# First loads in the order of need, and routing of 30 of 32 token tiles moved into the schedule, with the expert weights loaded in pieces

## Chip, cores and metric

One core of a Trainium2 chip runs the whole program. The metric is the device time of one execution in microseconds (us). A change of 1% of this kernel's time is 10.8 us.

## The reference, cut to what matters

```python
# x: (4, 1024, 256), ctx: (4, 154, 256); all fp32
x = x + cross_attention(layernorm(x), ctx)              # 16 heads of 16
h = layernorm(x)
def ffn(h):                                             # the block added to x at the end
    a = rmsnorm(h) * ln1_w
    q, k, v = a @ Wq + bq, a @ Wk + bk, a @ Wv + bv     # 16 query heads, 4 key heads, rope, rmsnorm
    out = causal_attention(q, k, v)
    out = out * sigmoid(out @ Wg + bg)
    y = h + out @ Wo + bo
    h2 = rmsnorm(y) * ln2_w
    top1 = argmax(h2 @ Wr + br)                         # one of 8 experts per token
    u1, u2 = split(h2 @ W1[top1] + b1[top1])            # W1: (8, 256, 1024)
    return y + (u1 * sigmoid(u2)) @ W2[top1] + b2[top1] # W2: (8, 512, 256)
x = x + ffn(h)
```

## The kernel before

The 4096 tokens are 32 tiles of 128 (T = 32, tile X = 8 * batch + k). Three stages follow each other.

**Start.** SyncE's queue (SP) loads context, weights, biases and the first x tiles; ScalarE (ACT) issues the 20 loads of the list `small`, one after the other, ahead of its first computation. The keys and values of the context are made, and `setup_step` scales and centres the weights of the second layernorm (`scale`, `sums`, `centre`).

**Attention, 32 tiles.** `work()` lists every step with engine, planned length, planned time and needs, and `Plan` turns that into a fixed order of steps for each engine, once, when the program is built. On the chip each engine runs its list in order and waits on semaphores; the planned lengths have no effect except through the order. The names: `q_hi` and `split` make the bf16 parts of the queries, `turn_q`, `turn_k`, `turn_qs` are transposing DMAs on SP, `row`, `max`, `shift`, `spread`, `key`, `exp_key`, `o`, `o_copy`, `on` are the cross attention of one tile, `scores`, `exp`, `mask`, `values`, `flush`, `so_turn`, `s_on`, `gate`, `gt`, `wo`, `x2`, `h2` the causal attention and what follows it. `h2` also makes the tile's logits; `store_base` and `store_h2` write the tile's rows into the DRAM table `rows_dram`. The bias table b12 (8 DMAs, `load_biases`) is issued by ACT and W1 of the even experts (`load_even`) too; W1 of the odd experts and all of W2 are issued by SP behind the last `store_h2`, since their room in SBUF is lent to attention.

**Routing and experts.** Behind `h2` of tile 31, VectorE (DVE) chooses the experts of all 32 tiles, TensorE (PE) sums ranks with a triangular matrix, DVE works out each token's place, writes one-hot rows (`row_hot`, `tile_hot`, `token`), and PE turns them into token numbers per expert tile (L918). From `idx` on, 39 expert tiles run: GpSimd (POOL) gathers 128 rows, PE turns them (L731), multiplies by W1 (L940) and W2 (L951), DVE and ACT do what lies between, POOL scatters.

A helper `own.link(...)` makes DVE wait for its own last instruction by semaphore.

Of the kernel before, what the change touches and what calls it, by code (L numbers as in the profile page):

```python
# [13 lines left out]
P = 128  # L14
# [28 lines left out]
N_QS = 3  # L43
LEAD = 4
# [11 lines left out]
def work():  # L56
# [10 lines left out]
    def ctx_of(b):  # L67
# [107 lines left out]
    add(DVE, 2500, 9, ("scale", 0, 0, 0), x("spread", 0))  # L175
# [6 lines left out]
    add(ACTE, 400, X_BATCH * 4 + 30, ("load_biases", 0, 0, 0), x("keys", T - 1))  # L182
    before = {}
# [57 lines left out]
def build(nc, a, out):  # L241
    ctx = ExitStack()
    with ctx:
# [47 lines left out]
        def room(n_words):  # L291
# [91 lines left out]
        total, cum = over(ra, T), over(rb, T)  # L383
# [8 lines left out]
        taken_by = sb("taken_by", [P, MT])  # L392
# [36 lines left out]
        s_w = sem("s_w")  # L429
        s_big = sem("s_big")  # L430
# [35 lines left out]
        which_f = rows_w1[RS:P, 4096:4096 + H * (P + KR)]  # L466
# [51 lines left out]
        def _(sp):  # L518
# [21 lines left out]
            for j in range(3, ST):  # L540
                load_x(0, j)
# [985 lines left out]
```

## Time and profile before

| what | us |
|---|---|
| median of 3 runs | 1079.43 |
| the 3 runs | 1079.43, 1079.25, 1085.1 |
| the profiled execution | 1081.88 |
| its span | 1080.1 |
| granted TensorE clock, mean | 0.949 of full |

The profiled execution took 1.8 us more than its span, and 2.45 us more than the median. In every timeline, times count from the start of the span; "idle before" names what the engine's wait ended with, and a source line L912 or so is a line of the kernel before. A clock of 1.00 is 2.4 GHz and 0.50 is 1.2 GHz.

### The profile page before, as it was taken

To read this page: it belongs to the slowest core of one execution; us is meant where nothing else is said; L and a number is where in the kernel's file an instruction comes from. 1 tells how busy PE (TensorE), PEld (TensorE's weight loads), DVE (VectorE), ACT (ScalarE), POOL (GpSimd) and SP (SyncE) were. 2 spreads that over 40 slices of the span, in tenths; PEclk is the share of its full clock that TensorE was granted. 3 is DMA by queue.
4 is the path that set the end of the run, shared out by engine and by line. 5 is a ranking of instruction groups with operands and counts; after the bars stand their busy time and mean duration, and the time that the engine had idled before them with its cause. 6 is when DMAs were issued, how large, how long until landed. Compare 5 with 4: busy or idle time off the path is not lost. (4 is left out here: it accounts for less than half of the span.)

```text
span 1080.1 us, 21304 instructions
## 1 busy us (share of the span) xinstructions
PE 942.6 (87%) x6758; PEld 529.5 (49%) x6759; DVE 706.4 (65%) x1850; ACT 588.0 (54%) x817; POOL 545.4 (51%) x760
## 2 busy tenths in 40 slices
PE   3677899899998999999899999899753999999995
PEld 2454455454455555555455545453221565666663
DVE  2768798778788987778887878675026344444442
ACT  1344566677766777766787777567641222222220
POOL 3146656565576666576566646566110244344341
PEclk9698899999999999999999999899885999999998
DMA  8422425434354424424343434642609122222210
GB/s 222 84 59 50 98 52 102 75 65 91 67 88 83 95 48 92 84 49 85 61 88 79 77 69 91 147 104 50 214 24 327 49 66 70 68 63 68 73 63 30
DMA packets 194168, 93.74 MB, mean 87 GB/s; under 512 B 158048, under 2 KB 187104, under 8 KB 194048
## 3 DMA queue, kind: packets, MB, share of 16 engines
q1 hardware_dynamic: 181600, 65.86, 28.9%
q0 software_dynamic: 4992, 15.34, 4.5%
q10 hardware_dynamic: 7488, 11.40, 3.4%
q8 instruction: 50, 0.82, 0.3%
q14 instruction: 38, 0.31, 0.1%
HBM read 41.07 MB, written 13.76 MB: 51 GB/s over the span
## 5 line engine op out<-in xcount | busy, mean ns | idle before, releaser
L1000 ACT ACTIVATE E<-ps_u 128x1024 f32<-128x1024 f32 (+1 forms) x384 | 370.5, 988 | 108.3 <-PE ps_u L854 59.0
L869 PE MATMUL ps_o<-E,Va 128*32 128x512 f32 x1152 | 154.9, 609 | 22.3 <-ACT E L1000 15.1
L1208 DVE TENSOR_REDUCE mx<-ps_m 128x3 f32<-128x462 f32 x192 | 109.9, 580 | 52.7 <-PE ps_m L786 51.0
L940 PE MATMUL ps_u<-W,E 128*128 x312 | 142.3, 600 | 0.6 <-DVE E L1417 0.6
L736 PE MATMUL ps_m<-b 128*128 128x256 f32 (+1 forms) x384 | 123.8, 447 | 8.6 <-DVE b L1339 4.0
L854 PE MATMUL ps_u<-W 97*128 97x512 bf16 x396 | 119.5, 389 | 3.9 <-issue 1.9
L615 POOL TENSOR_TENSOR h_rs<-safe_h_rs,minus_half 128x20 f32<-128x20 f32 x32 | 117.3, 3665 | 2.7
L985 ACT ACTIVATE ps_u<-b 128x1024 f32 x39 | 40.0, 1028 | 122.1 <-DVE E L1428 95.0
L662 POOL TENSOR_SCALAR_AFFINE_SELECT E<-E 128x1024 f32<-128x1024 f32 x64 | 73.9, 1156 | 60.7 <-ACT E L1000 60.4
L736 PEld LDWEIGHTS ps_m<-b 128*128 128x128 f32 x384 | 70.3, 197 | 41.6 <-issue 11.1
L940 PEld LDWEIGHTS ps_u<-W,E 128*128 128x128 f32 x312 | 57.0, 193 | 58.0 <-issue 58.0
L786 PE MATMUL ps_m<-Kx,W 96*128 96x154 bf16 x512 | 67.3, 239 | 19.0 <-issue 11.3
L985 ACT ACTIVATE b<-ps_m 128x256 f32<-128x256 f32 (+1 forms) x96 | 43.6, 454 | 59.9 <-PE ps_m L820 48.9
L951 PE MATMUL ps_m<-W,E 128*128 x312 | 73.9, 380 | 0.9 <-DVE E L1432 0.9
L786 PEld LDWEIGHTS ps_m<-Kx,W 96*128 96x128 bf16 x512 | 41.0, 100 | 58.8 <-issue 29.5
L1417 DVE COPY E<-ps_m 128x256 f32<-128x256 f32 x39 | 16.6, 424 | 73.2 <-PE ps_m L731 73.2
L1110 ACT ACTIVATE E<-ps_u 128x512 f32<-128x512 f32 x39 | 23.3, 597 | 69.9 <-PE ps_u L940 69.9
L951 PEld LDWEIGHTS ps_m<-W,E 128*128 128x128 f32 x312 | 56.4, 191 | 7.6 <-issue 1.6
L854 PEld LDWEIGHTS ps_u<-W 97*128 97x128 bf16 x396 | 32.3, 99 | 51.9 <-issue 31.3
L869 PEld LDWEIGHTS ps_o<-E,Va 128*32 128x32 f32 x1152 | 24.1, 108 | 67.6 <-issue 63.8
L691 POOL DMA_INDIRECT out<-E,idx_out x39 | 39.4, 1009 | 33.0 <-POOL idx_out L671 33.0
L854 PE MATMUL ps_u<-Qs,W 97*128 97x512 bf16 x180 | 54.0, 383 | 1.7 <-ACT E L1000 1.6
(198 smaller groups left out, 1706.5 us busy)
## 6 DMA issues: line engine op xcount, KB each, us to landing
b<-in_b ACTq DMA_DIRECT2D x8, 640.0 KB, 10.4
W<-in_x SPq DMA_DIRECT2D x32, 128.0 KB, 2.9
b<-in_xT SPq DMA_DIRECT2D x32, 128.0 KB, 2.6
token_rows<-base SPq DMA_DIRECT2D x32, 128.0 KB, 1.7
token_rows<-h SPq DMA_DIRECT2D x32, 128.0 KB, 2.0
W<-in_L_ffn_W ACTq DMA_DIRECT2D x8, 512.0 KB, 4.2
W<-in_L_ffn_W SPq DMA_DIRECT2D x4, 1024.0 KB, 9.7
W<-in_L_ffn_W SPq DMA_DIRECT2D x8, 512.0 KB, 10.9
```

Source lines behind the costliest of these rows:

```text
L615: pool.tensor_tensor(dst, safe[done][:, 0:w], minus_half[:, 0:w], ALU.pow).then_inc(ev(done), 1)
L662: pool.affine_select(out=e3, in_=e3, compare_op=ALU.is_ge, fill=0.0, base=0, pattern=[[0, 1024 // P], [1, P]], channel_multiplier=-1).then ...
L691: pool.indirect_dma_start(out=out, out_offset=bass.IndirectOffsetOnAxis(ap=idx_out[i][:], axis=0), in_=yr[i], in_offset=None).then_inc(s_y ...
L736: mm = pe.matmul(dst, xT_[:, k * P:(k + 1) * P], w[:, k], start=(k == 0), stop=(k == 1), skip_group_check=True)
L786: mm = pe.matmul(dst[:, (h % 3) * C:(h % 3 + 1) * C], q[0:RS, h], Kb[0:RS, h, 0:C], start=True, stop=True, skip_group_check=True)
L854: mm = pe.matmul(dst[:, (g % 2) * 512:(g % 2) * 512 + 512], Kst[0:RS + 1, b % 2, g, i * P:(i + 1) * P], Qs[Y % N_QS][0:RS + 1, HQ * g:HQ * ...
L869: mm = pe.matmul(ps_o[32 * g:32 * g + 32, :], Va[b % 2][:, i, g], E[e][:, (g % 2) * 512:(g % 2) * 512 + 512], start=(r == FIRST[n]), stop= ...
L940: mm = pe.matmul(dst, xT[i][:, k * P:(k + 1) * P], w, start=False, stop=(k == 1), skip_group_check=True)
L951: mm = pe.matmul(ps_m[2][:, 0:D], actT[:, k * P:(k + 1) * P], w, start=(k == 0), stop=(k == 3))
L985: return act.activation(dst, src, ACT.Copy, scale=scale)
L1000: act.activation(E[e][:, 0:width], ps_u[i][:, 0:width], ACT.Exp).then_inc(rd, 1)
L1208: dve.tensor_reduce(out=mx[:, 3 * c:3 * c + n], in_=src, axis=AX.X, op=ALU.max).then_inc(rd, 1)
```

## The change

**First loads.** `small` keeps nine loads, and ACT issues them only when `s_first` (SP's first biases and weights) has landed. Eleven loads form the list `later`, issued by ACT behind the third exponential of tile 0. The head mask comes as bf16 straight into `Kx` (it came as fp32 and was cast by DVE). `scale` goes from DVE to ACT. For the first batch the high parts of the keys and the copies into `Kx` go from ACT to DVE. SP issues x tiles 3 to 7 one by one behind `turn_q`.

**Routing.** `LATE` is 30. Choosing, ranks and places of tiles 0 to 29 and their one-hot rows (`choose`, `seen`, `ranks`, `places`, six `hots` of five tiles) become steps of the plan beside tiles 30 and 31. Behind the last `h2` only two tiles are left of these, then the experts' offsets, the tile one-hots and the token numbers. A tile now has two row one-hots of 128 x 128, so PE has 64 matmuls of 39 columns for the token numbers where it had 32 of 117. The matmuls that set PSUM's bits (`bits_set`) move ahead of the last ranks and are fp32 (identf, E[3]) where they were bf16.

**Weights.** SP issues W1 of the odd experts in halves and W2 per expert from the last `turn_qs` on, each as soon as its room is free; W1 halves 1 and 3 and W2 of expert 7 stay behind the last `store_h2`.

```diff
+LATE = T - 2
@@ work()
+            if b: (k_hi on ACTE, k_parts on DVE, as before)
+            else:
+                add(DVE, 1950, at + 1 + 2 * n, c("k_parts", n), c("kv_read"), c("kT", 0) if n else None)
-            add(ACTE, (1700, 560)[n], at + 2.5 + 2 * n, c("Kx", n), c("kT", n), ...
+            add(*((ACTE, (1700, 560)[n]) if b else (DVE, (1220, 370)[n])), at + 2.5 + 2 * n, c("Kx", n), c("kT", n), ...
-    add(DVE, 2500, 9, ("scale", 0, 0, 0), x("spread", 0))
+    add(ACTE, 2500, 7, ("scale", 0, 0, 0), x("q_hi", 1))
+    end = X_BATCH * 4 + 25
+    add(DVE, 2300, end, one("choose"), x("h2", LATE - 1), x("keys", T - 1), x("prep", T - 1))
+    add(DVE, 1200, end, one("seen"), one("choose"))
+    add(PE, 900, end, one("ranks"), one("seen"), take=M)
+    add(DVE, 2000, end, one("places"), one("ranks"), free=[one("ranks")])
+    for c in range(LATE // 5):
+        add(DVE, 2000, end, one("hots", c), one("places"), ...)
+    for e in range(4):
+        add(SP, 60, X_BATCH * 4 + 20, ("load_w2", e, 0, 0), ...)
+    add(SP, 60, X_BATCH * 4 + 20, ("load_q_hat_room", 0, 0, 0), x("prep", T - 1))
+    add(SP, 60, X_BATCH * 4 + 21, ("load_x_room", 0, 0, 0), ...)
+    (load_y_room, load_w2 4, load_k_room, load_w2 5, load_w2 6 likewise)
@@ scalar
+            act.wait_ge(s_first, len(biases) * 16)
             for dst, src in small:
                 act.dma_start(dst, src).then_inc(s_w, 16)
+                if what == "exp_key" ... if X == 0 and r == 2:
+                        for dst, src in later:
+                            act.dma_start(dst, src).then_inc(s_later, 16)
@@ sync
-            for e in range(1, NE, 2):
-                sp.dma_start(W1[:, e], ...)
-            for e in range(NE):
-                sp.dma_start(W2[:, e], ...)
+            load_w1(1, 1)
+            load_w1(3, 1)
+            load_w2(7)
@@ tensor, behind the plan
-            pe.wait_ge(ev("onehot"), 1)
-            pe.matmul(ps_u[0][:, 0:T * NE], upper[:], oh, start=True, stop=True)
-            pe.matmul(ps_u[0][:, 512:512 + T * NE], ones[:], oh, ...).then_inc(ev("ranks"), 1)
+            for i in range(N_BUFS[U]):
+                for half in range(2):
+                    mm = pe.matmul(ps_u[i][:, half * HID:(half + 1) * HID], identf[:], E[3][:, 0:HID], start=True, stop=True)
+            mm.then_inc(ev("bits_set"), 1)
+            pe.wait_ge(ev("late_seen"), 1)
+            ranks(ps_m[0][:, 0:(T - LATE) * NE], LATE, T)
+            pe.matmul(ps_m[0][:, 64:64 + NE], ones[:], seen[:, T - 1], ...).then_inc(ev("late_ranks"), 1)
             for g in range(4):
                 pe.wait_ge(ev("hot"), g + 1)
-                for t in range(G):
-                    mm = pe.matmul(ps_o[:, 0:3 * MT], row_hot[g][:, t], tile_hot[g][:, t]...)
+                for t in range(g * G, (g + 1) * G):
+                    for n in range(2):
+                        mm = pe.matmul((ps_o, ps_m[1])[n][:, 0:MT], hot[t][:, n], flat_hot[:, t], ...)
@@ vector
+            def row_hots(lo, hi):
+                for t in range(lo, hi):
+                    for n, value in ((0, token[:]), (1, float(t + 1))):
+                        i = ts(hot[t][:, n], row_no[:], place_row[:, t:t + 1], value, ALU.is_equal, ALU.mult)
@@ behind the plan
-            (choose, ranks, offsets, places, row_hot, tile_hot for T tiles)
+            choose(LATE, T)
+            own.link(tt(seen[:, LATE], seen[:, LATE - 1], onehot[:, LATE], ALU.add))
+            ...
+            places(LATE, T, ps_m[0][:, 0:(T - LATE) * NE])
+            row_hots(LATE, T)
+            own.link(tt(first_e[:], onehot[:], offset ..., ALU.mult))
+            own.link(dve.tensor_reduce(out=placef[:], in_=first_e[:], axis=AX.X, op=ALU.add))
+            own.link(tt(place_tile[:], place_tile[:], placef[:], ALU.add))
             for g in range(4):
+                tt(tile_hot[g], tile_no ..., place_tile ..., ALU.is_equal).then_inc(ev("hot"), 1)
```

Three places of the fixed order. First ScalarE at the start, before: the last loads of `small`, then the table load, `k_hi` (in `b`), `q_hi` (in `qf`) and `Kx`.

```order
L1003 DMA b<-in_qk_w 128x320
L1003 DMA b<-in_rope_c 128x8x16
L1003 DMA b<-in_rope_s 128x8x16
L1003 DMA upper<-in_upper 128x128
L985 ACT_TABLE_LOAD
L985 ACTIVATE W<-b 128x32x16
L985 ACTIVATE W<-b 128x16x16
L985 ACTIVATE W<-qf 128x16x48
L985 ACTIVATE Kx<-ps_u 96x16x128
```

After, from within `scale` (`b<-b,ln_rows` and `W<-ln_rows`; the nine loads of `small`, the table load and two `q_hi` stand ahead of it). `W<-qf` is the `q_hi` of tile 2, `W<-nmT` is `spread`, `E<-ps_u` are tile 0's exponentials, and the DMAs are the first of `later`.

```order
L1053 ACTIVATE b<-b,ln_rows 128x8
L1053 ACTIVATE b<-b,ln_rows 128x64
L1053 ACTIVATE W<-ln_rows 128x256
L1053 ACTIVATE W<-qf 128x16x48
L1053 ACTIVATE W<-nmT 32x1024
L1068 ACTIVATE E<-ps_u 128x1024 x2
L1068 ACTIVATE E<-ps_u 128x512
L1094 DMA count_e<-in_count_e 128x8
L1094 DMA tile_no<-in_row_no 128x39
L1094 DMA row_no<-in_row_no 128x128
L1094 DMA token<-in_token 128x1
L1094 DMA spare<-in_spare 128x1
```

The eleven loads of `later` stand between tile 0's exponentials and its `o_copy`; `scale` stands behind the second `q_hi`.

Second, SyncE's queue behind the `turn_qs` of tile 31, before.

```order
L571 DMA_TRANSPOSE W<-qs_tok 128x16x128
L574 DMA token_rows<-base 128x256
L579 DMA token_rows<-h 128x256
L574 DMA token_rows<-base 128x256
L579 DMA token_rows<-h 128x256
L574 DMA token_rows<-base 128x256
L579 DMA token_rows<-h 128x256
L582 DMA W<-in_L_ffn_W 128x2x1024 x4
L584 DMA W<-in_L_ffn_W 128x4x256 x8
```

After, the same place (128x1024 is half an expert of W1, 128x4x256 one expert of W2).

```order
L630 DMA_TRANSPOSE W<-qs_tok 128x16x128
L548 DMA W<-in_L_ffn_W 128x1024 x2
L551 DMA W<-in_L_ffn_W 128x4x256 x4
L548 DMA W<-in_L_ffn_W 128x1024 x2
L633 DMA token_rows<-base 128x256
L638 DMA token_rows<-h 128x256
L551 DMA W<-in_L_ffn_W 128x4x256
L633 DMA token_rows<-base 128x256
L638 DMA token_rows<-h 128x256
L548 DMA W<-in_L_ffn_W 128x1024 x2
L551 DMA W<-in_L_ffn_W 128x4x256 x2
L633 DMA token_rows<-base 128x256
```

Eight loads of 512 KB now stand ahead of the stores of tile 29, one ahead of those of tile 30 and four ahead of those of tile 31.

Third, VectorE from the `gt` of tile 31 on, before (`h` is `h2`; from `best` on it is the routing of 32 tiles).

```order
L1296 SCALAR_TENSOR_TENSOR gt<-gt,W 128x256
L1305 TENSOR_TENSOR W<-W,ps_m 128x256
L1306 TENSOR_TENSOR x2r<-yr_all,ps_m 128x8
L1311 SCALAR_TENSOR_TENSOR logits<-x2r,s_rs,b_r 128x8
L1313 SCALAR_TENSOR_TENSOR h<-W,s_rs,ln 128x256
L1368 TENSOR_REDUCE best<-logits 128x32
L1369 TENSOR_TENSOR rest<-logits,best 128x256
L1370 TENSOR_TENSOR rest<-rest,count_e 128x256
L1371 TENSOR_REDUCE best<-rest 128x32
L1372 TENSOR_TENSOR qf<-rest,best 128x256
L1375 COPY ra<-ps_u 128x256
L1377 SCALAR_TENSOR_TENSOR rb<-ones,ra 128x32 x8
```

After, from `h2` of tile 31 on.

```order
L1406 SCALAR_TENSOR_TENSOR h<-W,s_rs,ln 128x256
L1443 TENSOR_REDUCE best<-logits 128x2
L1444 TENSOR_TENSOR rest<-logits,best 128x16
L1445 TENSOR_TENSOR rest<-rest,count_e 128x16
L1446 TENSOR_REDUCE best<-rest 128x2
L1447 TENSOR_TENSOR qf<-rest,best 128x16
L1498 TENSOR_TENSOR rb<-rb,qf 128x8
L1500 TENSOR_TENSOR rb<-rb,qf 128x8
L1504 TENSOR_SCALAR padded<-ps_m 128x8
L1505 CAST whole<-padded 128x8
L1506 TENSOR_SCALAR whole<-whole 128x8
L1507 CAST padded<-whole 128x8
```

The operations behind `h` are 16 elements wide where they were 256; 60 of the 64 row one-hots stand ahead of the `s_on` of tile 31, and TensorE has `ranks` between two `scores` of tile 31.

## Rows read from the trace of the kernel before

**Rows 1.** The page, part 1: busy time of each engine.
```profile
PE 942.6 (87%) x6758; PEld 529.5 (49%) x6759; DVE 706.4 (65%) x1850; ACT 588.0 (54%) x817; POOL 545.4 (51%) x760
```

**Rows 2.** Stretches of the span: busy us (x instructions) per engine, TensorE clock, DMA share, GB/s.
```profile
27.00:60.00 33.00, 22.52 (x211) 16.44 (x211) 24.62 (x67) 12.26 (x16) 5.30 (x12) 0.72 0.34 69
...
60.00:100.00 40.00, 27.83 (x282) 19.33 (x280) 30.57 (x82) 17.56 (x28) 24.89 (x32) 0.91 0.30 60
...
200.00:700.00 500.00, 468.13 (x4039) 256.61 (x4037) 403.08 (x1103) 360.34 (x509) 310.52 (x397) 0.99 0.41 80
```

**Rows 3.** The same columns, a short stretch of the start.
```profile
21.00:24.00 3.00, 2.29 (x20) 0.99 (x12) 1.78 (x7) 0.00 (x0) 1.27 (x2) 0.85 1.05 283
```

**Rows 4.** Timeline of the start: start us, us, engine, line, operation [idle before].
```profile
0.80 0.43 ACTq L1003 DMA_DIRECT2D count_e<-in_count_e  x1
...
15.84 0.23 DVE L1335 CAST identb<-identf 128x128 bf16<-128x128 f32 x1 [12.65 <-DMA W<-in_which_head]
...
19.17 5.06 ACTq L1003 DMA_DIRECT2D upper<-in_upper  x1
...
26.39 0.83 ACT L985 ACTIVATE W<-qf 128x768 bf16<-128x768 f32 x1
...
35.85 0.95 PE L786 MATMUL ps_m<-Kx,W 96*128 96x154 bf16 x6 [0.85 <-ACT Kx L985]
...
44.83 1.03 PE L796 MATMUL ps_u<-W,Kx 128*128 128x128 bf16 x8 [0.56 <-DVE W L1224]
...
49.80 0.96 PE L895 MATMUL ps_o<-b,W 128*128 128x8 f32 x8
...
55.03 0.42 DVE L1231 TENSOR_TENSOR b<-ps_m,rsum 128x256 f32<-128x256 f32 x1
```

**Rows 5.** Timeline of tiles 30 and 31, the last two.
```profile
756.12 12.89 SPq L571 DMA_TRANSPOSE W<-qs_tok  x1
...
776.92 0.26 DVE L1289 RECIPROCAL s_rsum<-ps_m 128x16 f32<-128x16 f32 x1 [6.47 <-PE ps_m L731]
...
784.10 0.43 DVE L1296 SCALAR_TENSOR_TENSOR gt<-gt,W 128x256 f32<-128x256 f32 x1 [6.47 <-ACT gt L1078]
...
798.68 0.26 DVE L1289 RECIPROCAL s_rsum<-ps_m 128x16 f32<-128x16 f32 x1 [9.31 <-PE ps_m L731]
...
802.83 2.10 PE L736 MATMUL ps_m<-w_o,gt 128*128 128x264 f32 x4 [1.11 <-DVE gt L1296]
```

**Rows 6.** Timeline of the routing.
```profile
807.39 0.48 DVE L1313 SCALAR_TENSOR_TENSOR h<-W,s_rs,ln 128x256 f32<-128x256 f32 x1
...
810.57 17.11 SPq L584 DMA_DIRECT2D W<-in_L_ffn_W  x8
...
813.85 0.17 DVE L1379 TENSOR_SCALAR padded<-rb 128x8 f32<-128x8 f32 x1
...
815.08 0.42 DVE L1385 TENSOR_TENSOR rb<-rb,ra 128x256 f32<-128x256 f32 x1
...
820.86 0.97 PE L918 MATMUL ps_o<-E 128*128 128x117 bf16 x8 [8.58 <-DVE E L1400]
...
829.93 0.18 DVE L1413 CAST idx<-ids 128x39 uint32<-128x39 f32 x1
...
831.28 1.26 POOL L681 DMA_INDIRECT E<-token_rows,idx_in  x1 [0.92 <-POOL idx_in L671]
...
836.02 0.29 PEld L731 LDWEIGHTS ps_m<-identf,E 128*128 128x128 f32 x2 [4.87 <-DMA E<-token_rows,idx_in]
```

**Rows 7.** Timeline of the first expert tiles: TensorE after its idle time.
```profile
839.19 0.33 PEld L940 LDWEIGHTS ps_u<-W,E 128*128 128x128 f32 x1 [0.52 <-issue]
...
840.05 0.33 PEld L940 LDWEIGHTS ps_u<-W,E 128*128 128x128 f32 x1 [0.52 <-issue]
...
844.72 3.60 PE L940 MATMUL ps_u<-W,E 128*128 x8
```

**Rows 8.** DMA issues of the gathers: count, median us from issue to landing.
```profile
E<-token_rows,idx_in POOLq DMA_INDIRECT x39, 3.3
```

More of the change, by code:

```diff
@@ L382, in build @@
         best = sb("best", [P, T])
-        total, cum = over(ra, T), over(rb, T)
+        seen = over(rb, NE)
         padded = sb("padded", [P, NE])
@@ L474, in build @@
             biases.insert(-1, (xbias[:, n, :], a["xb"][n:n + 1, :].to_broadcast([P, D])))
-        for_keys = [(identf[:], a["identf"]), (which_f, a["which_head"])]
-        small = [
+        for_keys = [(identf[:], a["identf"]), which_of(0)]
+        later = [
             (count_e[:], a["count_e"].to_broadcast([P, NE])),
-            (tile_row[:], a["tile_row"].to_broadcast([P, MT])),
             (tile_no[:], a["row_no"][:, 0:MT].to_broadcast([P, MT])),
@@ L887, in own_step, with ranks @@
                     project(dst[:, 0:DR], gt, w_o[:]).then_inc(ev("wo_ps"), 1)
+            def ranks(dst, lo, hi):
+                of = lambda ap: ap[:, lo:hi].rearrange("p t e -> p (t e)")
+                pe.matmul(dst, behind[:], of(onehot), start=True, stop=False, skip_group_check=True)
+                return pe.matmul(dst, ones[:], of(seen), start=False, stop=True, skip_group_check=True)
             def sums():
@@ L905, in _ @@
                     sums()
+                if what == "ranks":
+                    dst = take("ranks", 0, 0, 0)
+                    pe.wait_ge(ev("seen"), 1)
+                    ranks(dst[:, 0:LATE * NE], 0, LATE).then_inc(ev("ranks"), 1)
                 ctx_step(what, r, b)
@@ L1007, in _ @@
                 X = Y = ST * b + k
+                if what == "scale":
+                    scale_rows()
                 if what == "exp":
@@ new lines, in row_hots, with route_step @@
+            def row_hots(lo, hi):
+                for t in range(lo, hi):
+                    for n, value in ((0, token[:]), (1, float(t + 1))):
+                        i = ts(hot[t][:, n], row_no[:], place_row[:, t:t + 1], value, ALU.is_equal, ALU.mult)
+                return i
+            def route_step(what, c):
+                if what == "choose":
+                    dve.wait_ge(ev("q_hat"), T)
+                    dve.wait_ge(ev("qs_split"), T)
+                    choose(0, LATE)
+                if what == "seen":
+                    for e in range(NE):
+                        i = dve.tensor_tensor_scan(seen[:, 0:LATE, e], ones[:, 0:LATE], onehot[:, 0:LATE, e], 0.0, ALU.mult, ALU.add)
+                    i.then_inc(ev("seen"), 1)
+                if what == "places":
+                    i, rd, _, after = turn("ranks", 0, 0, 0)
+                    dve.wait_ge(ev("ranks"), 1)
+                    places(0, LATE, ps_m[i][:, 0:LATE * NE])
+                    dve.sem_inc(rd, 1)
+                if what == "hots":
+                    if c == 0:
+                        dve.wait_ge(ev("key_ps"), 3 * T)
+                        dve.wait_ge(ev("so_T"), 3 * ST + 1)
+                        dve.wait_ge(s_qs[(T - 1) % N_QS], 16 * ((T - 1) // N_QS + 1))
+                    row_hots(5 * c, 5 * c + 5).then_inc(ev("row_hots"), 1)
@@ L1354, in _ @@
             for what, r, k, b in plan.steps[DVE]:
-                if what == "scale":
-                    setup_step(0)
+                route_step(what, r)
                 if what == "centre":
```

218 lines of the change are left out of this document (134 added, 84 removed).

## The prediction

> **What bounds the kernel now.** I read the busy times first: TensorE is busy 87% of the span [rows 1]. The stretches show where it isn't: from 200 to 700 us it works 468 of 500 us at a clock of 0.99, but from 27 to 60 us 22.5 of 33, and from 60 to 100 us 27.8 of 40 [rows 2]. So a start made earlier or a shorter hand-over to the experts can shorten the span, and work taken from another engine in between can't. After about the first 100 us the order of every engine is the same in both kernels until tiles 30 and 31, and the 39 expert tiles are the same again. Then I read the timelines of three places.
>
> In the start, ScalarE issues its 20 loads from 0.80 to 24.23 us, the last alone taking 5.06 [rows 4], while the DMA engines are full (share 1.05 at 283 GB/s [rows 3]). Only then come the table load and tile 0's `q_hi` at 26.39, `row` at 35.85, `key` at 44.83 and `on` at 55.03 [rows 4]. In tiles 30 and 31 VectorE waits 6.47 and 9.31 us ahead of `s_on` [rows 5]. In the routing, `h2` ends at 807.87 and `idx` at 830.11 (829.93 + 0.18), 22.2 us in which VectorE is the chain and TensorE idles; the gather is issued at 831.28 and TensorE starts on it at 836.02 [rows 6].
>
> **The start.** Ahead of ScalarE's loads SyncE now puts 2.23 MB (four ctxT of 154 KB, four xw of 256, x and xT of 128, four xb of 128, which_head 160 as bf16, ones and identf 64 each). At 283 GB/s [rows 3] that is 7.9 us, so `s_first` comes at 11 to 12. Nine loads follow. Unhindered one issue takes 0.43, over all 20 the mean was 23.4 / 20 = 1.17 [rows 4]: 4 to 10.5 us; I take 5, since what filled the DMA engines has landed. With the 1.28 us of the table load and 0.4 for what it waits on, `q_hi` starts at 18.8, 7.6 earlier. In front of `row` two further gains add up to 2.7: ScalarE no longer makes `k_hi` ahead of it, and the two copies into `Kx` lie on VectorE, which is free; `row` comes at 25.5, 10.3 earlier.
>
> Part of that goes back. `scale`, seven operations on ScalarE between two `q_hi`, must now end before `sums`, and `sums` stands on TensorE ahead of tile 0's `shift`. For `scale` I take 2.3 us, a third of a microsecond each (the nearest rows are 0.23 and 0.42 on VectorE). `sums` is two fp32 matmuls of 392 columns and six of 8. At the low clock 512 columns take 2 x 0.86 = 1.72 [rows 7], so 392 take 1.3 and two 2.6; with 0.12 per small half (0.96 / 8 [rows 4]), mostly beside weight loads, 3.5. Before, the same work lay behind `key` in cover. Of these 5.8 us about half hides behind the row maxima: `key` at 37.2, 7.6 earlier. Then the eleven loads of `later` stand on ScalarE between tile 0's exponentials and its `o_copy`. Each issue costs 0.5, 5.5 in all, where 2.0 more were idle: `o_copy` and, with `q_hi` and `split` of tile 3 ahead of it, `on` come at 49.5 instead of 55.03. **The start gains 5.5**; from 0 (what is won is lost in tiles 1 to 4, which also wait for x tiles now issued one by one) to 9 (`later` costs nothing, since `o` is late on TensorE anyway).
>
> **Tiles 30 and 31.** `ranks` is two fp32 matmuls of 240 columns. `wo`'s two of 264 took 2.10 at the low clock [rows 5], so 1.9, or 0.95 at the full clock that TensorE has in `scores`. They lengthen TensorE's work directly, as it is the bound there: 0.9 lost (0 to 2). `choose`, `seen` and `places` of 30 tiles stand on VectorE ahead of `s_on` of tile 30; some 20 operations of 0.17 to 0.42 fit in its 6.47 us of idle time and the 4 us of slack behind it, at no cost. Then 60 row one-hots of 128 x 128. Such an operation was not in the kernel; a CAST of that size took 0.23 [rows 4], one of 8 columns 0.17 and one of 256 columns 0.42 [rows 6]. I take 0.2, near the CAST of its size and type in and out: 12 us from about 779.6, with the rest of VectorE's work to 793.8, ahead of 798.68, where `s_on` of tile 31 stood [rows 5]. VectorE had 9.31 us to spare there, so they cost nothing; from about 0.28 each they would push `s_on`. 29 of them stand ahead of, or in turn with, `gt` of tile 30, which may slip from 784.10 to about 787.
>
> SyncE's eight loads of 512 KB stand ahead of the stores of tile 29. Until 769 the queue is held by the transposes (12.89 us for one pair of issues [rows 5]). Eight such issues took 17.11 before, under full load [rows 6]: they end between 773 and 786, and the stores follow, just ahead of when VectorE wants the same buffers again for tile 30. There 9 us of slack lie behind. No cost. The last three pieces land by 815, ahead of the first gather.
>
> **The routing.** From `h2`'s end at 807.87: five choosing operations 16 wide, 5 x 0.205 (0.17 and the gap to the next, 814.05 - 813.85 at the least) = 1.03; the two sums of `seen` 0.41: 809.3. TensorE, free from 804.9, meanwhile sets bits: four fp32 matmuls of 512 columns, 1.72 each at the low clock and 0.90 at the full one (3.60 for four [rows 7]), so done at 808.4 to 811.6; I take 810.0. That is the later of the two. Then three small rank matmuls in six halves, weight load included 1.0: 811.0. Six operations on padding and offsets 1.23, six on places 1.23, four row one-hots 0.8, and `first_e`, its reduction and the sum 0.46 + 0.46 + 0.21: 815.4. The first `tile_hot` 0.48: 815.9. Then 64 matmuls of 39 columns where there were 32 of 117 at 0.97 / 8 = 0.12 [rows 6]. The weight load beside them took 0.09, so I bound one at 0.05 to 0.10 and take 0.075: 820.8 (819.1 to 822.3). Five last operations 1.05: `idx` at 821.9, **8.2 earlier** (5.0 to 10.4). From `idx` to the first expert matmul 5.9 us passed before, of them 4.74 from the gather's issue to the first matmul on it [rows 6], where the median gather lands in 3.3 [rows 8]: the issue of W2 (810.57, 17.11) ran into it. With W2 landed, **1.0 earlier** (0 to 1.4).
>
> **The sum.** 5.5 + 8.2 + 1.0 - 0.9 = 13.8. The profiled execution of 1081.88 becomes 1068.1. It stands 2.45 above the median of the three runs, so the forecast of the median is 1079.43 - 13.8 = 1065.6. The bounds of the terms give 1061 to 1069 for this case when not all of them fall on one side. A measurement of this kernel tells about 1% from no change: below 1068.6 is faster, above 1090.2 slower.
>
> **Rivals.** *The start gives nothing back to the end.* For it speaks that in the first 100 us VectorE and ScalarE are also well filled (24.6 of 33, 30.6 of 40 [rows 2]), that `later` and the x tiles now stand in their queues, and that TensorE's clock is only 0.72 in the first stretch: tile 0 sooner doesn't mean tile 6 sooner. Against it, TensorE idles there for want of tiles. Gain 8.3: 1071. Chance 0.22. *The start gives more:* `on` isn't held by `later`, the clock rises sooner, 10 gained: 1060. Chance 0.09.
>
> *Half the routing's gain.* TensorE is cold all the way, `bits_set` ends at 811.6, and the 64 matmuls cost 0.12 each as before (7.7): 1.6 + 2.9 lost: 1070. Chance 0.12.
>
> *VectorE is held by the small one-hots.* If each costs 0.42, as 128 x 256 does, `gt` of tile 30 slips to 784.10 + 0.43 + 29 x 0.42 = 796.7 at worst, 791.8 with what fits into idle time, the 60 end at about 806, and `s_on` of tile 31 moves by 7.3: 1073. The CAST at 0.23 speaks against it. Chance 0.05. The Trainium skill has a rule on that side ("VectorE: DVE Perf Modes", the section "The TRN2 errata — SBUF-src ops pay a fixed extra latency per instruction"): each instruction pays a fixed cost, so work should go in tiles of 512 elements or more, and the change goes from 1024 elements (1.22 us for eight tiles [rows 6], 0.15 a tile) to 128. By its formula of (N + 151) cycles at 0.96 GHz one takes 0.29 us, an estimate from that page; 60 take 17.4, and the sum would come to 1066.6.
>
> *Slower: ScalarE's queue backs up at `later`.* Eleven issues cost 2.14 each (17.11 / 8 [rows 6]) if they meet full DMA queues, as x tiles and transposes might make them; 23.5 us in which no tile gets exponentials, 18 more than I count. It decides from about 1.8 us each, where start and routing gains are both eaten up. Net 4 slower: 1083. The DMA share of 0.34 in that stretch [rows 2] speaks against it. Chance 0.04.
>
> **How the numbers follow.** Forecast 0.48 at 1065.6; then 0.22, 0.12, 0.09, 0.05, 0.04 as above. A range of 1059.0 to 1075.5 holds the forecast, most of the rivals at 1060, 1070, 1071 and 1073, and leaves the slower case out. Faster than 1068.6: the forecast but for its upper edge, the 1060 case, and a small part of the 1070 cases, 0.60. Within 1%: 0.37. Slower: 0.03.
>
> **What the changed profile would show.** Right: `q_hi` at 18 to 20 us, `row` at 24 to 27, `key` at 36 to 39, eleven issues of 0.5 behind tile 0's exponentials, `on` near 49.5, and still 4 to 7 us of lead at 100 us; `ranks` near 1 us; row one-hots of 0.2 that end before `s_on` of tile 31; stores of tile 29 issued by 786; 14 us from `h2` to `idx`; 4 us or less from gather to its first matmul. The forecast fails first if tile 10 has no lead any more, or if TensorE waits for `bits_set` or its 64 matmuls longer than said.

## The result, and the profile after

The changed kernel took 1068.06 us (median of 4 runs, 1065.46 to 1069.63), the kernel before 1080.56 over its 4 runs (1079.25 to 1085.1). The ratio is 0.9883, with a 95% interval of 0.9844 to 0.9922: 12.5 us less, where 13.8 were forecast, and 2.5 above the forecast time. The profiled execution took 1065.46 us with a span of 1063.7, 16.4 less than the span of before.

The busy times, the stretches and the start of the changed kernel, against [rows 1], [rows 2] and [rows 4]. The page, part 1:

```profile
PE 943.7 (89%) x6800; PEld 532.4 (50%) x6801; DVE 712.5 (67%) x1917; ACT 586.1 (55%) x818; POOL 547.6 (51%) x760
```

Two stretches of the start (columns as in [rows 2]):

```profile
27.00:60.00 33.00, 23.69 (x160) 17.11 (x160) 19.08 (x53) 10.11 (x17) 6.06 (x12) 0.60 0.41 94
60.00:100.00 40.00, 32.21 (x289) 20.85 (x291) 30.31 (x81) 19.36 (x28) 24.16 (x31) 0.81 0.42 80
```

The timeline of tile 0:

```profile
16.03 3.81 ACTq L1072 DMA_DIRECT2D b_o<-in_bo  x1
...
21.17 0.84 ACT L1053 ACTIVATE W<-qf 128x768 bf16<-128x768 f32 x1
22.05 0.43 DVE L1226 SCALAR_TENSOR_TENSOR rest<-qf,W 128x256 f32<-128x256 f32 x1 [4.63 <-ACT W L1053]
...
28.12 0.37 DVE L1277 COPY Kx<-ps_u 96x416 bf16<-96x416 bf16 x1 [1.05 <-PE ps_u L825]
...
29.88 0.59 PE L844 MATMUL ps_m<-Kx,W 96*128 96x154 bf16 x3
...
34.96 2.91 PE L957 MATMUL ps_o<-b,ones 128*128 128x392 f32 x4
...
36.34 0.75 DVE L1305 SCALAR_TENSOR_TENSOR nmx<-mx,nmx 128x16 bf16<-128x16 f32 x1
...
37.66 1.72 PE L960 MATMUL ps_o<-b,W 128*128 128x8 f32 x8
...
40.15 0.29 PE L849 MATMUL ps_m<-identb,nmx 128*32 128x128 bf16 x1
...
43.61 1.89 PE L854 MATMUL ps_u<-W,Kx 128*128 128x128 bf16 x16 [0.49 <-DVE W L1315]
...
46.43 0.35 ACTq L1094 DMA_DIRECT2D count_e<-in_count_e  x1
...
52.70 0.60 ACT L1053 ACTIVATE b<-ps_m 128x512 f32<-128x512 f32 x1 [5.60 <-issue]
...
55.75 0.42 DVE L1322 TENSOR_TENSOR b<-ps_m,rsum 128x256 f32<-128x256 f32 x1
```

`q_hi` starts 5.2 us earlier than in [rows 4], `row` (L844) 6.0 and `key` (L854) only 1.2. Ahead of `row`, VectorE stands 4.63 us at the `split` of tile 0, which waits for `q_hi`, and the two copies into `Kx` stand behind it in VectorE's order; the second is done at 28.49. Ahead of `key`, `sums` (L957, L960 and what follows) holds TensorE from 34.96 until `shift` (L849) at 40.15. What `shift` needs from the row maxima (L1305) is ready at 37.09, so 2.1 of these 5.2 us are covered and 3.1 are not. Then ScalarE stands 5.60 us at the eleven loads, and `on` at 55.75 is 0.7 later than before. TensorE's granted clock is lower in both stretches than in [rows 2].

SyncE, TensorE, VectorE and ScalarE in tiles 30 and 31, against [rows 5] (L951 and L952 are `ranks`, L789 `so_turn` and L1380 the start of `s_on`, L1462 the first, 30th and 60th row one-hot, L1396 `x2`, L1163 `square` of tile 30):

```profile
762.39 1.06 SPq L548 DMA_DIRECT2D W<-in_L_ffn_W  x2
763.64 3.52 SPq L551 DMA_DIRECT2D W<-in_L_ffn_W  x4
...
769.34 1.01 PE L951 MATMUL ps_m<-qf,behind 128*128 128x240 f32 x2
769.87 0.43 SPq L633 DMA_DIRECT2D token_rows<-base  x1
770.13 1.01 PE L952 MATMUL ps_m<-rb,ones 128*128 128x240 f32 x2
...
771.47 0.60 PE L789 MATMUL ps_m<-identf,W 128*128 128x128 f32 x4
...
773.07 0.26 DVE L1380 RECIPROCAL s_rsum<-ps_m 128x16 f32<-128x16 f32 x1 [0.23 <-DVE place_tile L1457]
...
773.70 0.34 DVE L1462 TENSOR_SCALAR Kx<-row_no,place_row,token 128x128 bf16<-128x128 f32 x1
...
780.29 0.27 DVE L1462 TENSOR_SCALAR Kx<-row_no,place_row 128x128 bf16<-128x128 f32 x1
780.48 0.41 DVE L1387 SCALAR_TENSOR_TENSOR gt<-gt,W 128x256 f32<-128x256 f32 x1
...
783.52 0.42 ACT L1163 ACTIVATE W<-W 128x256 f32<-128x256 f32 x1 [1.73 <-DVE W L1396]
...
788.83 0.27 DVE L1462 TENSOR_SCALAR qs_tok<-row_no,place_row 128x128 bf16<-128x128 f32 x1
794.62 0.26 DVE L1380 RECIPROCAL s_rsum<-ps_m 128x16 f32<-128x16 f32 x1 [5.51 <-PE ps_m L789]
```

A one-hot starts every (780.29 - 773.70) / 29 = 0.227 us. They end 5.5 us ahead of `s_on` of tile 31, and yet others had waited for them: `gt` of tile 30 followed the 30th without a gap, and ScalarE stood 1.73 us at `square` for `x2`, which had ten one-hots ahead of it. And `s_on` of tile 30 started 1.0 us after TensorE had done `so_turn` (773.07 against 772.07), since `places`, which had waited for `ranks`, stood ahead of it; before, it followed within 0.05 us.

The routing, against [rows 6] (L981 are the matmuls that set bits, L991 those of the token numbers, first and last):

```profile
799.95 4.54 PE L981 MATMUL ps_u<-E,identf 128*128 128x512 f32 x8
802.62 0.48 DVE L1406 SCALAR_TENSOR_TENSOR h<-W,s_rs,ln 128x256 f32<-128x256 f32 x1
...
804.59 0.40 PE L951 MATMUL ps_m<-qf,behind 128*128 128x16 f32 x2
...
805.46 0.17 DVE L1504 TENSOR_SCALAR padded<-ps_m 128x8 f32<-128x8 f32 x1 [0.93 <-PE ps_m L985]
...
810.42 0.22 PE L991 MATMUL ps_o<-E,Kx 128*128 128x39 bf16 x1 [5.00 <-DVE E L1516]
...
812.54 0.20 PE L991 MATMUL ps_m<-E,qs_tok 128*128 128x39 bf16 x1
...
813.78 0.18 DVE L1530 CAST idx<-ids 128x39 uint32<-128x39 f32 x1
...
815.14 1.26 POOL L739 DMA_INDIRECT E<-token_rows,idx_in  x1 [0.92 <-POOL idx_in L729]
...
818.72 0.69 PE L789 MATMUL ps_m<-identf,E 128*128 128x128 f32 x2 [5.98 <-DMA E<-token_rows,idx_in]
```

From `h2`'s end (803.10) to `idx`'s (813.96) 10.9 us pass, before 22.2. The bits are set when VectorE asks for the ranks, and the 64 matmuls start 0.034 us apart (2.12 / 63), at the low clock, as their stretch shows:

```profile
810.00:813.00 3.00, 2.32 (x64) 2.20 (x64) 2.90 (x9) 0.00 (x0) 0.00 (x0) 0.50 0.02 7
```

### The profile page after: what moved, and what is told of

The parts are those of the page before. It is cut to its first block and busy times, and to the rows that moved or that the text cites. A ratio compares the mean times of both kernels' runs of the same rounds, so it can differ in the third digit from the quotient of the medians.

```text
span 1063.7 us, 21463 instructions
## 1 busy us (share of the span) xinstructions
PE 943.7 (89%) x6800; PEld 532.4 (50%) x6801; DVE 712.5 (67%) x1917; ACT 586.1 (55%) x818; POOL 547.6 (51%) x760
## 5 line engine op out<-in xcount | busy, mean ns | idle before, releaser
L794 PE MATMUL ps_m<-b 128*128 128x256 f32 (+1 forms) x384 | 125.5, 451 | 5.6 <-ACT b L1053 1.4
L1053 ACT ACTIVATE ps_u<-b 128x1024 f32 x39 | 40.0, 1028 | 109.7 <-DVE E L1545 95.9
L794 PEld LDWEIGHTS ps_m<-b 128*128 128x128 f32 x384 | 71.2, 200 | 41.9 <-issue 9.5
L1053 ACT ACTIVATE b<-ps_m 128x256 f32<-128x256 f32 (+1 forms) x96 | 43.6, 454 | 63.8 <-PE ps_m L878 43.3
L844 PE MATMUL ps_m<-Kx,W 96*128 96x154 bf16 x512 | 67.3, 239 | 12.9 <-issue 8.3
L844 PEld LDWEIGHTS ps_m<-Kx,W 96*128 96x128 bf16 x512 | 41.3, 100 | 51.5 <-issue 24.5
L712 POOL TENSOR_TENSOR base<-W 128x256 f32<-128x256 f32 x32 | 24.1, 753 | 63.6 <-DVE W L1396 53.3
```

Source lines behind the costliest of these rows:

```text
L794: mm = pe.matmul(dst, xT_[:, k * P:(k + 1) * P], w[:, k], start=(k == 0), stop=(k == 1), skip_group_check=True)
L844: mm = pe.matmul(dst[:, (h % 3) * C:(h % 3 + 1) * C], q[0:RS, h], Kb[0:RS, h, 0:C], start=True, stop=True, skip_group_check=True)
L1053: return act.activation(dst, src, ACT.Copy, scale=scale)
```

## The experiments

The kernels ran in three groups; each ratio is to the runs of the kernel before beside its own. A table behind them has the times from the traces.

**start_alone**: the kernel before with the start of the changed one (the diff's parts on `k_parts`, `Kx`, `scale`, `small`, `later`, the x tiles and the head mask; `later` has twelve loads here).

> The kernel before with the change of the start alone (nine loads behind s_first, eleven later, x tiles one by one, bf16 head mask, scale on ScalarE, keys of the first batch on VectorE); routing and weight loads as before. In the profile of the changed kernel tile 0's on came at 55.75, not earlier than 55.03, and yet the h2 of tiles 1 to 9 came 5.0 to 6.4 us earlier and of tiles 12 to 28 6.5 to 7.5 earlier. If that lead is the start's own and nothing else's, this kernel gains 5.5 to 7.5 us on the one before, with the same table of h2 times. If it was that execution's luck, the lead at tile 28 here is 3 us or less and the gain under 3.

1077.26 us (12 runs, 1073.89 to 1081.04), ratio 0.998 (0.9955 to 1.0005). On the trace of [rows 4] its `h2` leads by 3.6 us at tile 8 and by 4.1 at tile 28. On before_again (below) it leads by 4.7 and 1.8, and on routing_alone, which has the start of before, by 2.0 and -0.6. By the interval the start's gain isn't told from nothing here, and is under 5 us.

**routing_alone**: the changed kernel with the start of before (all loads in `small`, `k_hi` and `Kx` on ScalarE, the x tiles at once).

```diff
-    add(ACTE, 2500, 7, ("scale", 0, 0, 0), x("q_hi", 1))
+    add(DVE, 2500, 9, ("scale", 0, 0, 0), x("spread", 0))
-            act.wait_ge(s_first, len(biases) * 16)
...
```

> The kernel before with the routing moved and the weights in pieces alone; the start as before. From the profile of the changed kernel: 2.7 us lost between on of tile 31 and h2 of tile 31, 11.4 gained from h2 to idx, 1.2 from idx to the first expert matmul, 0.9 lost in the first expert tiles: a gain of 9.0. If the parts are additive, this and the start alone sum to the whole (12 to 16 us). If the routing's loss in tiles 30 and 31 hangs on the start's earlier arrival, this gains 10.5 or more.

1066.22 us (1065.31 to 1071.16), ratio 0.9875 (0.984 to 0.9911). Within the noise it has the whole gain, and more than the 9.0 that was expected. That sum had used the 2.7 us lost in tiles 30 and 31 of one pair of traces; over the traces below the loss is 1.1. The loss isn't smaller here for want of the new start: from `on` to `h2` of tile 31 it has 80.7 us, the changed kernel 81.1 in the mean.

**weights_last**: the changed kernel with the weights behind the last store.

```diff
-    for e in range(4):
-        add(SP, 60, X_BATCH * 4 + 20, ("load_w2", e, 0, 0), ...
...
+            for e in range(1, NE, 2):
+                load_w1(e, 0)
+                load_w1(e, 1)
+            for e in range(NE):
+                load_w2(e)
```

> The changed kernel with all loads of W1's odd experts (halves) and of W2 behind the last store_h2, as before; orders of the other engines unchanged. Theory 1: the 1.9 us for which TensorE stands at 764.7 with no cause shown, and the rest of the 2.7 lost in tiles 30 and 31, come from the 4 MB of weights that load there; then h2 of tile 31 is 2 to 3 us earlier than in the changed kernel. Theory 2: they come from ranks and from VectorE's new work; then h2 stays where it is. By both, the first expert matmul waits for the weights: some 6 MB behind h2, 19 us of issue and 10 of landing as before, so 10 to 14 us later than in the changed kernel, and the whole is near the time of the kernel before.

1081.42 us, ratio 1.0006 (0.9981 to 1.0032): all of the gain is gone. The routing itself is as quick as in the changed kernel (11.1 us), and then TensorE waits for the weights:

```profile
836.80 0.68 PE L753 MATMUL ps_m<-identf,E 128*128 128x128 f32 x2 [19.04 <-DMA W<-in_L_ffn_W]
```

In tiles 30 and 31 nothing is won by it: `h2` of tile 31 comes 80.8 us behind `on` of tile 31, in the changed kernel's traces 80.3 to 81.8. So a cost of the loads there isn't seen, and theory 1 fails; that `ranks` and VectorE's new work are the cost, as theory 2 says, isn't shown by this run.

**changed_again**: the changed kernel once more.

> The changed kernel itself, once more, to have its ratio and a second trace from the same chip as the other three. Expected 0.985 to 0.991 of the kernel before, with the lead of h2 at tile 8 between 5 and 6 us. If the step from 5.5 to 7 us between tiles 10 and 12 is a matter of one execution, it is missing or elsewhere here.

1067.46 us (6 runs, 1065.14 to 1072.63), ratio 0.9876 (0.9841 to 0.9911). Its lead at tile 8 on the trace of [rows 4] is 0.1 us, where the first trace of the same program had 5.5. A lead read from one trace of each was mostly the execution's.

**before_again**: the kernel before, once more.

> The kernel before, unchanged, for a second trace of its start. In the trace that the prediction used, TensorE's clock from 20 to 50 us was 0.67, 0.67, 0.54; in routing_alone, whose start is the same program, it was 0.50, 0.50, 0.50 and its h2 of tiles 1 to 3 came as the one before's. If the start differs from execution to execution by the clock granted, the h2 of tile 8 lies here up to 5 us from 321.80, with the same order of instructions. If it doesn't, it lies within 0.5 us.

1081.19 us (one run). `h2` of tile 8 at 322.94, 1.1 later than in the first trace. The stretch from 30 to 40 us had a clock of 0.67 there and has 0.50 here; `on` of tile 0 came at 54.74 all the same, 0.3 earlier than in [rows 4]. Three stretches of the second trace:

```profile
20.00:30.00 10.00, 7.13 (x41) 4.17 (x41) 5.92 (x18) 3.45 (x5) 1.74 (x4) 0.67 0.62 166
30.00:40.00 10.00, 5.65 (x35) 3.35 (x34) 6.54 (x15) 3.55 (x5) 2.75 (x6) 0.50 0.66 131
40.00:50.00 10.00, 7.42 (x55) 5.11 (x55) 8.79 (x23) 4.43 (x5) 0.35 (x2) 0.55 0.27 59
```

**tile0_first**: `sums` behind `key` of tile 0, `later` behind its `o_copy`.

```diff
-    add(PE, 2500, 9.5, ("sums", 0, 0, 0), ("scale", 0, 0, 0))
+    add(PE, 2500, 9.5, ("sums", 0, 0, 0), ("scale", 0, 0, 0), x("key", 0, 2))
                 if what == "exp_key":
...
-                    if X == 0 and r == 2:
-                        for dst, src in later:
-                            act.dma_start(dst, src).then_inc(s_later, 16)
                 if what == "o_copy":
...
+                    if X == 0:
+                        for dst, src in later:
+                            act.dma_start(dst, src).then_inc(s_later, 16)
```

> The changed kernel with sums moved behind key of tile 0 on TensorE (and with it centre on VectorE), and the eleven loads of later issued behind o_copy of tile 0 instead of ahead of it. Theory 1: sums (5.2 us on TensorE) and centre with the set-up behind it (2.4 us on VectorE) stood in tile 0's path, and the loads ahead of o_copy; without them key comes at 38 to 39 us instead of 43.6, on near 49 instead of 55.8, and about 3 us of it are left at tile 8: 0.997 of the changed kernel. Theory 2: tile 0's on is not what the start hangs on (the keys' room, the queues and the clock are), so on comes near 49 too, but h2 of tiles 5 to 9 stays where the changed kernel has it in an execution of the same clock (242.4 or 247.9 at tile 5), and the whole is 1.000 of it.

1065.51 us (1061.1 to 1068.86), ratio 0.9869 (0.9823 to 0.9914), not told from the changed kernel's by itself. Its start (L1053 the third `q_hi` and then `spread`, L854 `key`, L957 `sums`, L1322 `on`):

```profile
39.52 0.84 ACT L1053 ACTIVATE W<-qf 128x768 bf16<-128x768 f32 x1 [4.62 <-DMA W<-W]
40.38 1.05 ACT L1053 ACTIVATE W<-nmT 32x1024 bf16<-32x1024 bf16 x1
...
41.66 1.06 PE L854 MATMUL ps_u<-W,Kx 128*128 128x128 bf16 x8
...
44.38 1.53 PE L957 MATMUL ps_o<-b,ones 128*128 128x392 f32 x4
...
52.21 0.42 DVE L1322 TENSOR_TENSOR b<-ps_m,rsum 128x256 f32<-128x256 f32 x1
```

`key` comes 1.9 and `on` 3.5 us earlier than in the changed kernel, less than the 5 and 7 expected: next, `spread` stands on ScalarE behind a `q_hi` that waits 4.62 us for the transposing DMA. At tile 8 it stands at 314.95, ahead of every trace of the other starts; both_moves, with the same start, has 315.33.

**warm_start**: matmuls that nobody reads in TensorE's idle time (nine and two behind the first keys, six behind `o` of tile 0).

```diff
+                    if b == 0:
+                        keep_busy((9, 2)[n])
+            def keep_busy(n):
+                for _ in range(n):
+                    pe.matmul(ps_o[:, 0:D], ones[:], xw[:, 0, 0], start=True, stop=True, skip_group_check=True)
```

> The changed kernel with matmuls added that no one reads, in TensorE's idle time of the start: nine of 256 fp32 columns behind the turning of the first keys, two behind the second, six behind o of tile 0. Theory 1: the first 100 us are as long as the clock makes them (0.50 from 20 to 50 us in both traces of the changed kernel, 0.67 in the first trace of the one before). If the added work raises the clock there, the rows, sums and keys of tile 0 run in half the time, on comes 3 us earlier, the lead of 5.5 us at tile 8 that one trace of the changed kernel had and the other had not is there, and the runs scatter less. Theory 2: the clock is not won by it; then the added matmuls (0.86 each at the low clock) delay row and o_turn of tile 0 by 0 to 3 us, and the whole by as much or nothing.

1067.74 us (1064.41 to 1068.78), ratio 0.9886 (0.9843 to 0.9929): as the changed kernel. The clock from 20 to 30 us is 0.89 where it was 0.51, and from 30 to 40 us, where TensorE has its rows and `sums`, 0.50 again; `on` of tile 0 comes at 56.25, not 3 us earlier:

```profile
20.00:30.00 10.00, 6.31 (x39) 4.76 (x37) 5.37 (x13) 1.22 (x2) 1.49 (x3) 0.89 0.50 110
30.00:40.00 10.00, 7.93 (x33) 5.50 (x34) 6.56 (x16) 3.75 (x9) 1.48 (x3) 0.50 0.44 93
```

Theory 2 held for this amount and place. That the clock makes the start's length was not shown by it, nor excluded.

**hots_twice**: each of the 60 row one-hots written twice.

```diff
+                        if hi <= LATE:
+                            own.link(ts(hot[t][:, n], row_no[:], place_row[:, t:t + 1], value, ...))
                         i = ts(hot[t][:, n], row_no[:], place_row[:, t:t + 1], value, ALU.is_equal, ALU.mult)
```

> The changed kernel with each of the 60 row one-hots of tiles 0 to 29 written twice, the second behind the first by semaphore: 60 more operations of 0.23 to 0.3 us on VectorE, 14 to 18 us. In the changed kernel they end at 789.1 and s_on of tile 31 comes at 794.6, so 5.5 us are spare there. Theory 1: the slack is as I read it: gt of tile 30 slips by 7 us or more and s_on of tile 31 by 8 to 12 us, and h2 of tile 31 with it: about 1.01 of the changed kernel. Theory 2: gt, x2 and h2 of tile 30 already hold up tile 31 in the changed kernel, whose h2 of tile 30 had lost 5 us of its lead; then the loss is larger than 12 us, since every operation counts from the first on.

1082.69 us, ratio 1.0036 (1.0005 to 1.0067). The changed kernel did not run in this group; against its ratio of 0.988 this is 1.016. ScalarE and TensorE in tile 30:

```profile
792.57 2.10 PE L794 MATMUL ps_m<-w_o,gt 128*128 128x264 f32 x4 [11.05 <-DVE gt L1387]
```

```profile
798.64 0.42 ACT L1163 ACTIVATE W<-W 128x256 f32<-128x256 f32 x1 [15.96 <-DVE W L1396]
```

`h2` of tile 31 comes 96.6 us behind `on`, 15.5 later than in the changed kernel. The added operations were dearer than I had put them: a pair took 0.57 us, so 60 more 20.8. The waits are those that theory 2 names: TensorE stands 11.05 us at `wo` for `gt`, and ScalarE 15.96 at `square` for `x2`. But 20.8 less the 5.5 that were idle ahead of `s_on` is 15.3, which is theory 1's sum with the true price: VectorE works right up to `s_on` at 811.26, and TensorE, with all its waiting, had `so_turn` done at 809.7. The time doesn't tell the two apart; hots_behind does.

**hots_behind**: 40 of them behind `h2` of tile 30.

```diff
-        add(DVE, 2000, end, one("hots", c), one("places"), ..., x("turn_qs", T - 1))
+        add(DVE, 2000, end, one("hots", c), one("places"), ..., x("turn_qs", T - 1), x("h2", T - 2) if c > 1 else None)
```

> The changed kernel with 40 of the 60 row one-hots moved on VectorE behind h2 of tile 30; 20 stay ahead of its gt. In the changed kernel 29 stood ahead of that gt and 10 more between gt and x2, and ScalarE stood 1.73 us at square of tile 30 waiting for x2, with the exponentials of tile 31 behind it; doubled, the one-hots made that wait 15.96. Theory 1: this is what the one-hots cost, so square waits under 0.4 us, s_on of tile 31 comes 1.5 to 2.5 us earlier against on of tile 31 than in the changed kernel (there 73.75 us after it), the 40 end at about 791 against s_on at 792 to 793, and the loss from on to h2 of tile 31 falls from 1.7 to 2.7 us to about 0.5. Theory 2: ranks and the loads are the loss; then s_on stays 73.75 us behind on of tile 31.

1068.11 us (1063.42 to 1069.3), ratio 0.9865 (0.9831 to 0.99). In the trace `square` waits no more, and `s_on` comes 70.9 us behind `on` of tile 31 (changed_third, on the same chip: 72.0). ScalarE's `square`, then VectorE's last one-hot ahead of `s_on`:

```profile
786.90 0.41 ACT L1163 ACTIVATE W<-W 128x256 f32<-128x256 f32 x1
```

```profile
797.85 0.27 DVE L1462 TENSOR_SCALAR qs_tok<-row_no,place_row 128x128 bf16<-128x128 f32 x1
798.39 0.26 DVE L1380 RECIPROCAL s_rsum<-ps_m 128x16 f32<-128x16 f32 x1 [0.27 <-PE ps_m L789]
```

The place is won, 1.4 us to `h2` against changed_third and about 2.2 against the mean of the changed kernel's three traces. In the seven traces with the one-hots single and in the old place, `s_on` comes 72.0 to 74.0 us behind `on` of tile 31; here and in both_moves it is 70.9 and 71.3. In the time of the whole the gain isn't told from noise: the median is 0.65 us below changed_third's.

**both_moves**: tile0_first and hots_behind in one.

> The changed kernel with both moves: sums and later behind tile 0's key and o_copy, and 40 row one-hots behind h2 of tile 30. If the two are additive: 1.5 to 2.5 us from the one-hots and 0 to 3 from the start, 1063 to 1066 us, 0.983 to 0.986 of the kernel before.

1062.4 us (1060.1 to 1067.22), ratio 0.9833 (0.9796 to 0.9869). Each of its six runs is below each of the six of the changed kernel beside it. It is faster than both kernels, and a little better than the 1063 to 1066 expected from adding the two.

**changed_third**: the changed kernel beside these two.

> The changed kernel itself beside the last two, so that they can be set against its runs on the same chip. Expected 0.985 to 0.991 of the kernel before; in its trace s_on of tile 31 73.5 to 74 us behind on of tile 31.

1068.76 us (1067.69 to 1069.11), ratio 0.9881 (0.985 to 0.9913). `s_on` of tile 31 came 72.0 us behind `on`, not 73.5 to 74.

From each trace: `on` of tile 0 and `h2` of tile 8 (us from the start), then the differences from `on` of tile 31 to `h2` of tile 31, from there to the end of `idx`, and from that to the first matmul on gathered rows.

| kernel | tile 0 | tile 8 | on to h2 | h2 to idx | idx to matmul |
|---|---|---|---|---|---|
| before | 55.03 | 321.80 | 79.1 | 22.2 | 5.9 |
| before_again | 54.74 | 322.94 | 80.9 | 22.2 | 5.3 |
| start_alone | 56.08 | 318.24 | 80.0 | 22.3 | 4.8 |
| routing_alone | 55.71 | 320.22 | 80.7 | 11.0 | 4.8 |
| changed | 55.75 | 316.25 | 81.8 | 10.9 | 4.8 |
| changed_again | 55.76 | 321.72 | 81.2 | 11.3 | 4.8 |
| changed_third | 55.49 | 320.26 | 80.3 | 11.3 | 4.8 |
| weights_last | 55.99 | 321.96 | 80.8 | 11.1 | 17.8 |
| warm_start | 56.25 | 318.89 | 81.6 | 11.1 | 4.9 |
| hots_twice | 55.83 | 318.45 | 96.6 | 10.9 | 4.8 |
| tile0_first | 52.21 | 314.95 | 82.2 | 10.9 | 4.9 |
| hots_behind | 56.61 | 322.68 | 78.9 | 10.9 | 4.9 |
| both_moves | 51.82 | 315.33 | 79.5 | 10.9 | 4.8 |

## Why the prediction came out, and where it did not

The time lay in the range and the gain within 1.3 us of the forecast, but the forecast case is not what happened: two of its terms were mis-sized, by 3.8 and 3.0 us, in opposite directions. That they nearly cancel is luck.

**The start, 5.5 forecast.** The seven traces that have the changed kernel's start unaltered (four further names beside the three of the changed kernel: start_alone, weights_last, hots_twice, hots_behind) have tile 8 at 319.9 in the mean, the three with the start of before at 321.7: 1.7 us, among traces of one program that lie 5.5 apart. At `on` of tile 31 the same means are 725.5 and 726.0, so 0.5 is left. By whole runs start_alone gains 2.2, with an interval that reaches from a loss of 0.5 to a gain of 4.9, and routing_alone is as fast as the changed kernel. So the means give 0.5 to 1.7, and the runs exclude 5.5 but no value between nothing and 4.9. The prediction's own sign of failing came too: `h2` of tile 10 stands at 345.60 in the first trace of the changed kernel, but at 352.28 in changed_again, where before it was 351.55.

The step that failed is that of tile 0, in four places. `s_first` came at 11.9, as forecast (the list of loads ahead of it names four ctxT, but its sum of 2.23 MB holds one, as the trace does). `q_hi` was forecast 7.6 earlier and came 5.2: the nine loads behind `s_first` took 7.9 us instead of 5, the ninth alone 3.81. `row`, forecast at 25.5, came at 29.88: VectorE was said to be free for the copies into `Kx`, but in its order they stand behind a `split` that waits for `q_hi`, and when they were done TensorE was busy with another tile's matmuls (L794). From `row` to `key` 13.7 us passed instead of 11.7, so `key`, forecast at 37.2, came at 43.61. `sums` took 5.2 us of TensorE at the low clock instead of 3.5; `scale` was hidden and 3.1 of `sums` were not, near the 2.9 allowed, and the set-up on VectorE, which had no term, stood behind it in the same chain. Last, `later` cost 0.57 each and not 0.5, and the sum of the term didn't follow from its parts: 7.6 at `key`, less 5.5 of issues, with 2.0 idle before, is 4.1 and not 5.5. In no trace with this start does `on` of tile 0 come as early as the 49.5 forecast or ahead of [rows 4]; it is 55.5 to 56.6. tile0_first takes `sums` and `later` out of the way and moves `on` by 3.5 us, so these two were shown to cost; no run moved the copies into `Kx`.

What came is near the rival in which the start gives nothing to the end. Of its reasons, `later` in ScalarE's queue is seen in the trace; whether the well filled VectorE and ScalarE or the low clock count as well isn't shown. The lead of 5.5 us in the first trace agrees with the forecast and is no evidence for it.

**Tiles 30 and 31, 0.9 lost.** From `on` to `h2` of tile 31 the three traces with the old routing have 80.0 us in the mean (79.1 to 80.9), the three of the changed kernel 81.1 (80.3 to 81.8): 1.1 lost. The size was near, but the traces speak for another cause, so it owes something to luck as well. The forecast gave the loss to `ranks`, which took 1.6 us from 769.34 to 770.93; but `ranks` stands in hots_behind and both_moves as well, and there the stretch is 78.9 and 79.5, no longer than before. The one-hots were forecast at 0.2 and cost 0.227 each, but "no cost" failed: I set them against the idle time ahead of `s_on` of tile 31 and let `gt` of tile 30 slip, without asking who waits for `x2` behind it. ScalarE does, in order, with the exponentials of tile 31 behind it: 1.73 to 1.82 us in each of the seven traces with the one-hots in that place. In hots_twice that wait grows to 15.96 us, and in hots_behind and both_moves it is gone; from `on` to `h2` hots_behind has 1.4 us less than changed_third, and both_moves 2.7 less than tile0_first. A second "no cost" failed as well: `choose`, `seen` and `places` were set against idle time ahead of `s_on` of tile 30, but `places` waits for `ranks` there, and `s_on` comes 1.0 us behind `so_turn`, 1.4 in changed_third and routing_alone. Since hots_behind has that delay too, it isn't shown to reach `h2` of tile 31.

The Trainium skill ("VectorE: DVE Perf Modes", the section "The TRN2 errata — SBUF-src ops pay a fixed extra latency per instruction") says that small tiles pay a fixed cost each. Its formula, which it gives for additions of two fp32 tensors, comes to 0.29 us for 128 elements, an estimate; the trace has 0.227 from start to start, and the measurement decides. That they are dear was true here for another reason than their length, namely where they stand.

Two sums of that rival are off: with 0.29 each `s_on` would move by 0.5 and not 1.0 (1066.1), and with 0.42 the 60 would end at 807.0 and not 806 (1074). Its 1.22 us for eight tiles is in the trace (VectorE at 818.35), though not among the lines of [rows 6].

**SyncE's loads, no cost.** Right: issued from 762.39 on, one after another in 7.4 us, the stores of tile 29 behind them at 769.87, and weights_last finds nothing to win. That run also shows what the prediction passed over: without the loads in the schedule the routing's whole gain turns into a wait of TensorE for weights. That condition had no line in the sum.

**The routing, 8.2 forecast (5.0 to 10.4).** 22.2 became 10.9 to 11.3: 11.2 less in the mean of the ten traces that have it, beyond the range. The chain was as forecast and two sizes in it were not. The token matmuls: 0.034 us each instead of 0.05 to 0.10, so from the first of them to VectorE's first read of their result (at 812.80) 2.4 us instead of 4.9. Their price had been taken from 117 columns, where the weight load beside them had 0.09, which was no floor. And the bits: set by 804.5, 4.5 us for what was put at 5.1; from `h2` to `padded` 2.4 us instead of 3.1.

**From `idx` to the experts, 1.0.** 5.3 in the mean of the traces with the old routing, 4.8 with the new: 0.5. But start_alone, with W2 behind `h2` as before, has 4.8 too; that the traffic of W2 costs it is not shown.

With the measured terms the sum is 1.7 + 11.2 + 0.5 - 1.1 = 12.3, and the medians differ by 12.5; with the start's lead as it is at tile 31 it would be 11.1, so the agreement is closer than the terms are known. What stays open: why executions of one program differ by up to 5.5 us within the first 320 us. In two traces of the changed kernel `on` of tile 0 comes at 55.75 and 55.76, and `h2` of tile 5 at 242.39 and 247.86, so the difference arises between them. Their granted clock differs in the same stretches, but a clock that is itself an outcome of when TensorE works can't be called the cause from these traces. Also open is why TensorE stood 1.9 us at 764.7 in the first trace of the changed kernel, with `s_on` of tile 30 then 52.2 us behind `on` of tile 31; tile0_first has 52.5, the other traces with the new routing 50.4 to 50.8.

## What to carry to other kernels

Idle time in front of one step of an in-order engine is slack only for work that stands directly in front of that step. For work put earlier, ask at each step that it passes who waits for it and what that engine has queued behind. And a lead that builds up in a start with a varying clock needs several traces of both kernels: here one pair gave 5.5 us, which was mostly luck, and the routing moved alone had the gain, provided that the data which it now needs earlier comes earlier too.

## What the hardware showed that was not expected

A bf16 matmul of 39 columns with weights of its own started every 0.034 us here, at a granted clock of 0.50. A load issued while the DMA engines were full held its queue for microseconds (3.81 for `b_o` here, at a DMA share of 0.91 from 16 to 20 us, and 5.06 for the last in [rows 4]), and an issue at quiet times 0.45. Two VectorE operations of 128 x 128 without a semaphore between them started 0.227 us apart; in hots_twice an operation that waited for the one before it started 0.35 us behind it, and the next, without a wait, 0.26 us later. One core's executions of one program spread over 12.9 us (1071.87 to 1084.79 for 23 runs of the kernel before).
